# GNN with a mixture of experts: where each tile's first-layer weights w1 come from and which engine brings them

## What was changed

The ring of w1 is gone; four fixed places take its memory, and tile t uses place t mod 4. ScalarE's queue loads w1 from DRAM for each tile, also where the expert is the one of the tile before: the first four loads when the tables of tiles are ready, then in step t, behind the gelu of tile t-1, that of tile t+3. VectorE's copy is gone, and layer 1 waits for the load itself. The wait for w2 and b2 of the expert, which stood ahead of VectorE's copy, now stands ahead of ScalarE's gelu. The word that describes a tile holds the expert of tile t+3 in place of t+1. SyncE waits for all w1 loads before it reads the results back.

```diff
-        w1s = part(0, RING * K * H).rearrange("p (s k h) -> p s k h", s=RING, k=K)
+        w1t = part(0, W1RING * K * H).rearrange("p (s k h) -> p s k h", s=W1RING, k=K)
...
-                sp.dma_start(w1s[:, s, :, :], w1[ds(e, 1), :, :].rearrange("e (k p) h -> p (e k) h", p=P)).then_inc(w_in[s], 16)
                 sp.dma_start(w2s[:, s, :, :], w2[ds(e, 1), :, :].rearrange("e (k p) d -> p (e k) d", p=P)).then_inc(w_in[s], 16)
...
+            for s in range(W1RING):
+                loaded = sp.to_reg(((n_tiles + (2 * W1RING - 2 - s)) // W1RING) * 16)
+                sp.wait_ge(tiles_ready, 1)
+                sp.wait_ge(w1_in[s], loaded)
...
+            def load_w1(s, e):
+
+                act.dma_start(w1t[:, s % W1RING], w1[ds(e, 1), :, :].rearrange("e (k p) h -> p (e k) h", p=P)).then_inc(w1_in[s % W1RING], 16)
 
             def gelu(t, s, e):
+                landed = act.to_reg(e + 1)
+                act.wait_ge(tiles_ready, 1)
+                act.wait_ge(w_landed, landed)
                 act.wait_ge(tile_done, t + (RING - 1))
...
+            for t in range(W1RING):
+                load_w1(t, act.snap((act.value_load(tile_i[0:1, 1, t:t + 1], min_val=0, max_val=XMAX) >> TPE.bit_length() - 1) & (NEXP - 1)))
             turned(0, 0)
             turned(1, 1)
...
                         with act.If(t < last):
-                            e = expert_before(t)
+                            code = word(t)
                             turned(t + 1, s + 1)
-                            gelu(t - 1, s - 1, e)
+                            gelu(t - 1, s - 1, act.snap(code & (NEXP - 1)))
+                            load_w1(s + W1RING - 1, act.snap((code >> EB) & (NEXP - 1)))
...
-            def layer1(t, s):
-                pe.wait_ge(w1_ready, t + 1)
+            def layer1(t, i, s):
+                pe.wait_ge(tiles_ready, 1)
+                pe.wait_ge(w1_in[s % W1RING], i * (16 * RING // W1RING) + (s // W1RING * 16 + 16))
...
-                        m = pe.matmul(hT_ps[s % 2][:, c, :], w1c[s % 2][:, k, c * P:(c + 1) * P], xT[:, s % 2, k, :],
+                        m = pe.matmul(hT_ps[s % 2][:, c, :], w1t[:, s % W1RING, k, c * P:(c + 1) * P], xT[:, s % 2, k, :],
...
-            def stage_w1(t, s, e):
-
-                ws = dve.snap(e & (RING - 1))
-                landed = dve.to_reg(e + 1)
-                dve.wait_ge(tiles_ready, 1)
-                dve.wait_ge(w_landed, landed)
-                dve.wait_ge(h_done, t + 1)
-                dve.tensor_copy(w1c[s % 2], w1s[:, ds(ws, 1), :, :].rearrange("p s k h -> p (s k) h")).then_inc(w1_ready, 1)
...
                             code = dve.value_load(tile_i[0:1, 0, ds(t, 1)], min_val=0, max_val=((XMAX + 1) << 2 * EB) - 1)
-                            with dve.If(t < last):
-                                stage_w1(t + 1, s + 1, dve.snap((code >> EB) & (NEXP - 1)))
                             result(t - 1, s - 1, dve.snap(code & (RING - 1)))
```

More of the change, by code:

```diff
@@ L37 @@
 AHEAD = 6
+W1RING = 4
 HC = 16
@@ L185, in gnn_kernel @@
         T5 = T4 + RING * D
-        w1c = [part(T5 + s * K * H, K * H).rearrange("p (k h) -> p k h", k=K) for s in range(2)]
         b1_s = work[0:NEXP, T5:T5 + H]
@@ L195, in gnn_kernel @@
               + [result_mem[NFG][:, 0:K * P].rearrange("p (k n) -> p k n", k=K)])
-        assert T5 + 2 * K * H <= AW + OHW and T5 >= AW and (NB + 2) * D <= AW + OHW and NFG // 2 * RW <= NB * D and LT + NSLOT // P * 4 <= NB * 2 * D
+        assert T5 + H <= AW + OHW and T5 >= AW and RING % W1RING == 0 and (NB + 2) * D <= AW + OHW and NFG // 2 * RW <= NB * D and LT + NSLOT // P * 4 <= NB * 2 * D
         NWIN = NWT * P
@@ L360, in gnn_kernel @@
         w_in = [sem(f"w_in{s}") for s in range(RING)]
-        tx_done, tx_ready, w1_ready, h_done, h1_ready, tile_done, y_ready = (
-            sem("tx_done"), sem("tx_ready"), sem("w1_ready"), sem("h_done"), sem("h1_ready"), sem("tile_done"), sem("y_ready"))
+        w1_in = [sem(f"w1_in{s}") for s in range(W1RING)]
+        tx_done, tx_ready, h_done, h1_ready, tile_done, y_ready = (
+            sem("tx_done"), sem("tx_ready"), sem("h_done"), sem("h1_ready"), sem("tile_done"), sem("y_ready"))
         y_in, f_in = [sem(f"y_in{g}") for g in range(NFG + 1)], [sem(f"f_in{g}") for g in range(NFG + 1)]
@@ L517, in _ @@
             for s in range(2):
-                sp.wait_ge(w_in[s], 48)
+                sp.wait_ge(w_in[s], 32)
                 sp.sem_inc(w_landed, 1)
@@ L526, in _ @@
                     continue
-                sp.wait_ge(w_in[s - RING // 4], 48)
+                sp.wait_ge(w_in[s - RING // 4], 32)
                 sp.sem_inc(w_landed, 1)
@@ L532, in _ @@
                     freed = sp.value_load(ends_i[0:1, ds(e - RING, 1)], min_val=2, max_val=2 + TMAX)
-                    landed = sp.to_reg((i + (0 if s < 2 else 1)) * 48)
+                    landed = sp.to_reg((i + (0 if s < 2 else 1)) * 32)
                     sp.wait_ge(tiles_ready, 1)
@@ L541, in _ @@
             for s in range(RING - 2, RING):
-                sp.wait_ge(w_in[s], NEXP // RING * 48)
+                sp.wait_ge(w_in[s], NEXP // RING * 32)
                 sp.sem_inc(w_landed, 1)
@@ L848, in turned, with word @@
                 nc.scalar.copy(xT[:, s % 2], tx_ps[s % 2]).then_inc(tx_ready, 1)
-            def expert_before(t):
-                return act.snap(act.value_load(tile_i[0:1, 0, ds(t, 1)], min_val=0, max_val=((XMAX + 1) << 2 * EB) - 1) & (NEXP - 1))
+            def word(t):
+                return act.value_load(tile_i[0:1, 0, ds(t, 1)], min_val=0, max_val=((XMAX + 1) << 2 * EB) - 1)
+            def load_w1(s, e):
+                act.dma_start(w1t[:, s % W1RING], w1[ds(e, 1), :, :].rearrange("e (k p) h -> p (e k) h", p=P)).then_inc(w1_in[s % W1RING], 16)
             def gelu(t, s, e):
+                landed = act.to_reg(e + 1)
+                act.wait_ge(tiles_ready, 1)
+                act.wait_ge(w_landed, landed)
                 act.wait_ge(tile_done, t + (RING - 1))
@@ L868, in _ @@
                         with act.If(t < last):
-                            e = expert_before(t)
+                            code = word(t)
                             turned(t + 1, s + 1)
-                            gelu(t - 1, s - 1, e)
+                            gelu(t - 1, s - 1, act.snap(code & (NEXP - 1)))
+                            load_w1(s + W1RING - 1, act.snap((code >> EB) & (NEXP - 1)))
                         with act.Else():
                             with act.If(t < last + 1):
-                                gelu(t - 1, s - 1, expert_before(t))
+                                gelu(t - 1, s - 1, act.snap(word(t) & (NEXP - 1)))
             nc.scalar.preload_act_table(ACT.Sqrt)
@@ L1179, in tiles_from @@
                     turn(t + 1, i + (s + 1) // RING, (s + 1) % RING)
-                    layer1(t, s % RING)
+                    layer1(t, i, s)
                     layer2(t - 1, s - 1, slot_before(t))
@@ L1189, in _ @@
             turn(1, 0, 1)
-            layer1(0, 0)
+            layer1(0, 0, 0)
             with pe.Fori(0, TLOOP // RING) as i:
@@ L1607, in _ @@
             dve.scalar_tensor_tensor(tile_f[:, 2, :], tile_f[:, 1, :], float(TPE), tile_f[:, 0, :], ALU.mult, ALU.add)
-            dve.scalar_tensor_tensor(tile_f[:, 3, 1:TT - 1], tile_f[:, 1, 2:TT], float(NEXP), tile_f[:, 1, 0:TT - 2], ALU.mult, ALU.add)
+            dve.scalar_tensor_tensor(tile_f[:, 3, 1:TT - W1RING + 1], tile_f[:, 1, W1RING:TT], float(NEXP), tile_f[:, 1, 0:TT - W1RING], ALU.mult, ALU.add)
             dve.drain()
@@ L1646, in _ @@
                 keep_list(dve.snap(dve.value_load(tile_i[0:1, 1, t:t + 1], min_val=0, max_val=XMAX)), 0, t)
-            dve.wait_ge(b1_ready, 1)
-            for t in range(2):
-                stage_w1(t, t, dve.snap(dve.value_load(tile_i[0:1, 1, t:t + 1], min_val=0, max_val=XMAX) >> TPE.bit_length() - 1))
             with dve.Fori(0, TLOOP // RING) as i:
```

## What the kernel has to compute

```python
logits = x @ Wg + bg
vals, idx = jax.lax.top_k(logits, 2)
gates = jax.nn.softmax(vals, axis=-1)
# rows of x sorted by expert: h has shape (expert, row, 256)
h1 = jax.nn.gelu(jnp.einsum('ecd,edh->ech', h, w1) + b1[:, None, :], approximate=False)  # w1: (64, 256, 512)
h2 = jnp.einsum('ech,ehd->ecd', h1, w2) + b2[:, None, :]                                 # w2: (64, 512, 256)
core = jnp.zeros((N, D)).at[tok_s].add(g_s[:, None] * y_s)
```

## The kernel as it stood

| what | before |
|---|---|
| time, median of 3 runs (lowest to highest) | 1638.75 us (1635.71 to 1639.59) |
| the profiled execution: its time / its span | 1640.02 us / 1638.2 us |
| busy share of the span: TensorE, VectorE, ScalarE, GpSimd | 90%, 67%, 42%, 29% |
| granted TensorE clock, mean | 0.954 of full speed |
| experts' stage: first transposes, last matmuls | 1030.5 us, about 1528 us |
| VectorE's copy of w1 (L1636) | 125 times, mean 755 ns, 94.4 us in all |
| ScalarE's gelu (L859) | 496 times, mean 369 ns, 141.8 us in all |
| layer 2 (L1170) | 992 matmul instructions, 8 a tile |
| DMA from 1000 to 1540 us | 114.01 MB, mean 211 GB/s |

### Its profile

How to read it: one execution, slowest core, us unless ns; L and a number is a source line. 1 busy time by engine, 2 the same in 40 slices (tenths; PEclk the granted TensorE clock), 3 DMA queues, 4 the chain that set the end, 5 groups by cost and what they waited for, 6 DMA issues and landing times.

```text
span 1638.2 us, 42109 instructions
## 1 busy us (share of the span) xinstructions
PE 1477.8 (90%) x11682; PEld 1252.4 (76%) x11683; DVE 1093.3 (67%) x2598; ACT 696.1 (42%) x1604; POOL 468.9 (29%) x442
## 2 busy tenths in 40 slices
PE   5987968999999999999999996799999999999653
PEld 4866756888888888888887885788898888888552
DVE  6976888788788788788788784344444444444376
ACT  1647765344444444444444441233333333333247
POOL 4345200112112112112112113455555555545100
PEclk9999978999999999999999998899999999999785
DMA  9211210101101101101101202876768757762584
GB/s 299 84 58 56 63 37 1 53 14 39 51 13 39 51 13 39 51 13 39 51 13 39 77 15 85 291 250 211 230 205 268 233 179 252 228 223 89 205 278 156
DMA packets 146063, 188.11 MB, mean 115 GB/s; under 512 B 16085, under 2 KB 114168, under 8 KB 145731
## 3 DMA queue, kind: packets, MB, share of 16 engines
q1 hardware_dynamic: 126002, 150.59, 28.4%
q0 software_dynamic: 18144, 35.99, 7.0%
q10 hardware_dynamic: 1872, 1.02, 0.2%
HBM read 141.42 MB, written 51.21 MB: 118 GB/s over the span
## 4 chain that ended last, share of the span: by engine, by line
PE 80%; DVE 6%; issue 4%; ACT 4%; DMA 2%; DVEq 2%; SPq 1%; another core or an unknown queue 1%; ACTq 0%; POOL 0%; POOLq 0%
PE banks L1055 35%; PE banks L1161 13%; PE banks L1170 12%; PE banks L1043 9%; PE banks L959 3%; DVE work L1266 3%; PE banks L940 3%; PE banks L1147 2%; PE banks L1074 1%; SPq L557 1%; DMA work<-ytab 1%; ACT big L899 1%; ACT work L679 1%; PE banks L1064 1%; DVE big L1716 1%
## 5 line engine op out<-in xcount | busy, mean ns | idle before, releaser
L1055 PE MATMUL banks<-parts_r,counts_r 128*128 128x512 f32 x2401 | 604.3, 401 | 1.4 <-issue 1.0
L1055 PEld LDWEIGHTS banks<-parts_r,counts_r 128*128 128x128 f32 x2401 | 437.5, 189 | 89.8 <-issue 4.8
L789 ACT CAST counts_r<-banks 128x784 fp32r<-128x784 f32 x392 | 301.3, 817 | 427.8 <-PE banks L1043 425.6
L1266 DVE TENSOR_TENSOR work<-edge,iota_two 128x1024 bf16<-128x1024 bf16 (+1 forms) x784 | 434.2, 623 | 32.2 <-PE banks L1043 24.8
L623 POOL DMA_INDIRECT lists<-entry,slot x98 | 119.6, 1221 | 718.1 <-DVEq L1525 644.2
L1161 PE MATMUL banks<-work 128*128 128x128 f32 x1984 | 250.0, 279 | 12.6 <-DVE work L1636 4.9
L1161 PEld LDWEIGHTS banks<-work 128*128 128x128 f32 x1984 | 232.7, 193 | 26.2 <-issue 17.1
L1170 PE MATMUL banks<-big,work 128*128 x992 | 234.7, 380 | 1.2 <-ACT work L859 1.2
L1636 DVE COPY work<-work 128x1024 f32 x125 | 94.4, 755 | 184.3 <-PE banks L1161 107.2
L1043 PEld LDWEIGHTS banks<-work 128*128 128x128 bf16 x3136 | 153.2, 99 | 71.1 <-issue 70.1
L1043 PE MATMUL banks<-work 128*128 128x98 bf16 x3136 | 185.1, 210 | 17.0 <-DVE work L1266 9.0
(11 more groups left out here) (219 smaller groups left out, 1176.9 us busy)
## 6 DMA issues: line engine op xcount, KB each, us to landing
work<-in_L_gnn_w_dram SPq DMA_DIRECT2D x64, 512.0 KB
big<-in_L_gnn_w_dram SPq DMA_DIRECT2D x64, 512.0 KB
ytab<-zeros SPq DMA_DIRECT2D x11, 1024.0 KB
big<-in_L_gnn_b_dram SPq DMA_DIRECT2D x64, 128.0 KB
restab<-big SPq DMA_DIRECT2D x7, 896.0 KB, 4.1
big<-xtab SPq DMA_DIRECT2D x7, 896.0 KB
res_mem<-restab SPq DMA_DIRECT2D x24, 256.0 KB, 2.9
xtab<-pair_mem SPq DMA_DIRECT2D x24, 256.0 KB, 2.2
```

Source lines behind the costliest of these rows:

```text
L789: nc.scalar.copy(counts[h][:, :, i * WB * WN:(i + 1) * WB * WN].rearrange("p b (h w) -> p h b w", h=2), built_ps[i % 2][:, :, 0:WB * WV // ...
L1055: last = pe.matmul(agg_ps[h], counts[h][:, b, :], parts[:, b, :], start=(b == 0), stop=(b == NB - 1))
L1266: return dve.tensor_tensor(hot, digits.rearrange("p (c t) -> p c t", t=2).unsqueeze(2).to_broadcast([P, c, n, 2]), iota_two[:, 0:n, :].uns ...
```

## Timing with the edit

Slower: a run takes 3.7% more time than it did.

The changed kernel takes 1700.29 us (median of 9 runs, 1694.23 to 1705.56) against 1639.75 us (median of 10, 1635.71 to 1645.59) for the kernel before: a ratio of 1.0369, 95% interval 1.035 to 1.0389. It is 60.5 us slower.

What follows compares the result with a forecast made beforehand. The prediction took TensorE to bound the experts' stage, sometimes held up by VectorE's copy of w1. From 1639 us it took 16 for the copy and added 2 for the start: 1625 us, range 1610 to 1642.

Steps and rivals of the forecast that it cites:

- the list of what the change adds: ScalarE's step per tile: a weight DMA costs 0.38 us to issue, 0.8 us with address, waits and masks.
- The rival it named: Experts' stage: ScalarE becomes the pace at 3.97 us a step, ending near 1650 us; slower by over 0.3% given 0.16.
- The copy's worth: Experts' stage: taking w1's copy off VectorE returns two thirds of TensorE's 24 us excess, 16 us.
- TensorE's own issue: Experts' stage: the rest of the 0.19 us a tile over the chain is TensorE's instruction issue, and stays.
- The forecast that the queues have room: Experts' stage: 31 MB more loads add 64 GB/s to 237; queues have moved 368, so loads land in time.
- The start: Start of the experts' stage: four w1 loads, 2 MB, run beside the first gathers and add 2 us.

## Looking back

### Why the prediction was wrong

- **Main cause.** The kernel became 60.5 us slower because ScalarE's loop over the tiles, unrolled eight times, grew from 314 to 378 instructions, and from then on its code was fetched again in every pass. ScalarE stood at the loop's head for 4.87 us (median). TensorE ran out of gelu results for 3.3 us each time on average, and in the stall read closely it then took 1.8 us more for its next eight matmul instructions, at a granted clock of 0.50. Against the same kernel with the loop body halved, the experts' stage was 82 us longer, 5.5 us for each of 15 passes; some 26 of them (491.7 before against 466.1) were won back by the copy that is gone, which leaves the 56 us that the stage grew. With the loop body halved and nothing else changed the stalls went and the kernel was 0.9871 of the one before; with 64 idle instructions added to the kernel before, the stalls came, at 1.0213.
- **The step that failed** is the list of what the change adds. The prediction counted for ScalarE a DMA issue, address, waits and masks as time per step (0.8 us) and asked only whether that fitted in its idle gap. It never counted them as code, so the refetch, 5.5 us a pass, stood at nothing in the sum. The rival it named, ScalarE as the pace at 3.97 us a step, did not occur either: between stalls the step was 3.74 us, with the same 2.14 us gap, an issue taking 0.39 us. The outcome was slower, as that rival had it, by another mechanism, and 1700 us lies outside both the range (1610 to 1642) and the rival's 1650.
- **The copy's worth was right in kind and too small.** A tile's chain on TensorE is 3.74 us and its measured pace was 3.93 in one stretch, an excess of 24 us over 124 tiles. Two thirds of it, 16 us, were to come back, the rest being put down to TensorE's own issue. Over the whole stage the pace was 3.97 us (491.7 / 124), an excess of 28 us, and nearly all of it came back: the stage of the changed kernel with half the body was 466.1 us, 3.76 a tile. The kernel before with the same half body took 494.2, 28 us more, in an execution 6 us above its median; by the medians of the times (1656.88 and 1636.52 us) the difference is 20.4 us, which has the longer start in it. TensorE's issue held next to nothing, 0.02 us a tile.
- **Traffic.** The forecast that the queues have room was right: at 302 GB/s from 1100 to 1500 us the step was still 3.73 us, and no layer 1 waited for its weights. What it did not see is that traffic lengthens a stall that is there: with one eighth of each w1 load, and every instruction kept, the stalls cost 2.9 us a pass instead of 5.5. In the kernel before with 64 idle instructions added, stalls took 2.5 to 2.7 us where data kept the DMA engines under 0.3 busy at their start, and 5.6 to 7.2 us at 0.9 or more.
- **The start.** 2 us were given to the four w1 loads beside the first gathers. The timelines of the two kernels, before and then after, show the first gather and the transposes that wait for it:

```profile
1027.55 1.04 POOL L646 DMA_INDIRECT work<-xtab,kept  x1 [4.52 <-DVE kept L1626]
...
1030.47 0.66 PE L1147 MATMUL banks<-ident,work 128*128 128x128 f32 x2 [11.44 <-DMA work<-xtab,kept]
```

```profile
1025.02 1.04 POOL L650 DMA_INDIRECT work<-xtab,kept  x1 [4.53 <-DVE kept L1641]
...
1029.85 1.09 PE L1161 MATMUL banks<-ident,work 128*128 128x128 f32 x4 [13.34 <-DMA work<-xtab,kept]
```

  From 2.92 to 4.83 us: 1.9 us, as forecast for this wait. The net effect is not shown to be a loss: the gather itself came 2.5 us earlier in the changed kernel, and its transposes 0.6 us earlier (1029.85 against 1030.47).
- **What was left to read.** Nothing in the rows read of the kernel before shows how near the loop was to this; what could be known is the size of the loop body and that the change adds 64 instructions to it. The Trainium skill, "Runtime: NRT & Kernel Launch", section "Instruction fetch mechanics", says that most engines hold 32 KiB of instructions in two lines of 16 KiB, 256 instructions each, and that a taken branch to code outside them waits for a DMA. The traces agree in kind: instruction packets in each pass, and the wait at the branch back. In size they agree less plainly. The packets are of about 8 KB. From the page's figures I estimate some 24 KiB for 378 instructions and some 20 for 314, both under 32 and both over one line. Whether the body's place against the lines decides, no run here tells: none moved the loop and kept its size.

### What to carry to other kernels

Where a change puts work into an unrolled loop of one engine, count that engine's instructions in the body, not only its time, and look at the instruction queue of the DMA part of the profile: packets there in steady state mean that the loop no longer stays loaded. Here unrolling by four instead of eight cured it, turned +3.7% into -1.3% (each against the kernel before on the same chip), and cost nothing (0.9995 for the kernel before). The limit itself lies between 314 and 378 instructions for this loop where it stands; another loop's is not known from this. An added transfer that is meant to cost only bandwidth must not be waited for by the queue that feeds the kernel, or it measures that wait.

### What the runs showed of the hardware

- ScalarE's loop of 314 instructions ran with no instruction packet in 400 us (one, where w1 was loaded twice, and one in the two kernels with half the body), those of 378 with 52 to 60, about 5 of 8 KB a pass, whatever the added instructions were.
- The wait for that code was longer where the DMA queues were busy. In the changed kernel and its form with one eighth of each w1 load, where all instructions are the same, it cost 5.5 us a pass at 261 GB/s (over 1100 to 1500 us) and 2.9 us at 168 GB/s. In the kernel before with 64 idle instructions, single waits took 2.56 us with the DMA engines 0.16 busy in their first 2.5 us and 5.85 us at 1.01.
- An idle time of 3.7 us on TensorE was followed by eight matmul instructions that took 3.5 us in place of 1.73, with a granted clock of 0.50 from 1214 to 1215 us (1.2 GHz, the lower level); a third of this stall's price was paid after it was over.
- ScalarE's issue of a 512 KB load took 0.39 us and lay beside its gelu work without lengthening its step of 3.73 us.
